# Second batch norm of a graph layer: scale moved into the matrix that turns the groups, beta into the rows

**Trace summary.** How to read it: one execution, slowest core, us unless ns; L and a number is a source line. 1 busy time by engine, 2 the same in 40 slices (tenths; PEclk the granted TensorE clock), 3 DMA queues, 4 the chain that set the end, 5 groups by cost and what they waited for, 6 DMA issues and landing times.

```text
span 227.7 us, 5165 instructions; the slowest of 8 cores (226.0 to 227.7 us)
## 1 busy us (share of the span) xinstructions
PE 213.6 (94%) x1359; PEld 132.6 (58%) x1359; DVE 183.8 (81%) x422; ACT 180.5 (79%) x322; POOL 64.4 (28%) x84
## 2 busy tenths in 40 slices
PE   6899999999999999999999999999999999999950
PEld 6866666666654344444444487775454767888720
DVE  1479999999999879999999585569886856857783
ACT  3399999999995999999999665278977777787543
POOL 2485767767681100000000069300000000000232
PEclk9999999999999999999999999999999999999995
DMA  4999754500081000000000000000000000000013
GB/s 119 247 295 312 204 151 86 181 4 0 1 273 55 0 1 0 0 1 3 0 0 0 0 1 4 0 3 1 0 0 4 0 3 1 0 4 0 0 50 138
DMA packets 6795, 12.21 MB, mean 54 GB/s; under 512 B 880, under 2 KB 2032, under 8 KB 6640
## 3 DMA queue, kind: packets, MB, share of 16 engines
q1 hardware_dynamic: 6480, 11.56, 17.4%
q10 hardware_dynamic: 288, 0.33, 0.4%
HBM read 10.83 MB, written 1.05 MB: 52 GB/s over the span
## 4 chain that ended last, share of the span: by engine, by line
PE 82%; DVE 6%; issue 4%; ACT 3%; POOL 2%; DMA 1%; DVEq 0%; ACTq 0%; POOLq 0%
PE ps L790 12%; PE ps L951 9%; PE ps L755 5%; PE ps L752 5%; PE ps L753 5%; PE ps L919 5%; PE ps L910 4%; PE ps L911 4%; PE ps L737 3%; PE ps L738 3%; PE ps L739 3%; PE ps L813 2%; PE ps L812 2%; PE ps L817 2%; PE ps L848 2%
## 5 line engine op out<-in xcount | busy, mean ns | idle before, releaser
L1153 ACT ACTIVATE store<-ps,gate_bias 128x256 f32<-128x256 f32 (+2 forms) x78 | 40.1, 563 | 8.6 <-PE ps L919 3.9
L1047 ACT ACTIVATE store<-ps 128x512 f32<-128x512 f32 x64 | 36.6, 599 | 2.8 <-PE ps L755 1.7
L1293 DVE BATCH_NORM_STATS2 chan_st<-store 128x6 f32<-128x512 f32 x58 | 37.4, 679 | 0.6 <-ACT store L1047 0.3
L1084 ACT ACTIVATE store<-store,bn_shift,bn_scale 128x1024 f32<-128x1024 f32 (+1 forms) x33 | 36.5, 1182 | 0.9 <-DVE bn_shift L1278 0.9
L790 PE MATMUL ps<-store,w_rows 128*128 128x512 f32 x64 | 30.3, 596 | 0.6 <-ACT store L1084 0.3
L652 POOL TENSOR_TENSOR ln_rstd<-ln_var,minus_half 128x4 f32<-128x4 f32 x7 | 7.2, 1023 | 78.1 <-DVE ln_minus_mean L1400 78.0
L911 PE MATMUL ps<-store,lstm 128*128 128x256 f16 (+5 forms) x102 | 24.9, 283 | 0.0
L910 PE MATMUL ps<-store,lstm 128*128 128x256 f16 (+5 forms) x102 | 24.6, 283 | 0.0
L951 PE MATMUL ps<-store,lstm_rows 128*128 128x256 f32 (+2 forms) x80 | 24.0, 443 | 0.0
L737 PE MATMUL ps<-ahat,half_ring 128*128 128x128 f16 x128 | 23.6, 222 | 0.1
L739 PE MATMUL ps<-ahat,half_ring 128*128 128x128 f16 x128 | 23.6, 222 | 0.0
(11 more groups left out here) (172 smaller groups left out, 469.9 us busy)
## 6 DMA issues: line engine op xcount, KB each, us to landing
x_ring<-x_nbd SPq DMA_DIRECT2D x14, 256.0 KB, 7.9
lstm_rows<-x_nbd SPq DMA_DIRECT2D x14, 256.0 KB, 6.3
rows<-x_nbd SPq DMA_DIRECT2D x4, 256.0 KB, 7.2
lstm_rows<-wih_t SPq DMA_DIRECT2D x1, 1024.0 KB, 7.7
lstm_rows<-whh_t SPq DMA_DIRECT2D x1, 768.0 KB, 9.2
out<-rows SPq DMA_DIRECT2D x2, 256.0 KB, 2.1
w_rows<-w_t SPq DMA_DIRECT2D x2, 128.0 KB, 7.1
out<-rows SPq DMA_DIRECT2D x2, 128.0 KB, 2.5
```

Of the source, the lines that this page charges most:

```text
L1047: nc.scalar.activation(store[:, h, c * BANK:(c + 1) * BANK], ps[:, product_bank(c, h), :], ACT.Copy)\
L1084: nc.scalar.activation(hidden, hidden, ACT.Relu, bias=bn_shift[:, h:h + 1], scale=bn_scale[:, h:h + 1])\
L1153: nc.scalar.activation(unit_act(n, gate), ps[:, u.banks[j], 0:u.cols], ACT.Tanh if gate == G else ACT.Sigmoid, bias=gate_bias[:, row:row + ...
L1293: nc.vector.bn_stats(chan_st[:, h, c, :], stored).then_inc(chan_stats, 1)
```

**Timings so far.**

| what | value |
|---|---|
| time, median of 3 (lowest to highest) | 228.76 us (228.17 to 229.59) |
| the profiled execution: its own time, its span | 229.48 us, 227.7 us |
| busy PE / DVE / ACT / POOL | 213.6 / 183.8 / 180.5 / 64.4 us |
| share of PE in the chain that ended last | 82% |
| granted clock of PE from 125.7 to 220 us | 1.00 |

**Task.**

```python
# layer 0, on x of 128 batches x 128 nodes x 128 features
agg = jnp.einsum('nm,bmd->bnd', A_hat, x).reshape(-1, d)
h   = relu(batchnorm(agg @ W1.T + b1, g1, be1))   # over all 16384 rows
z   = batchnorm(h @ W2.T + b2, g2, be2)           # the second batch norm
x   = layernorm(x + z)
# layer 1: two graph convolutions with adj (relu), four small LSTMs over
# windows of 1 to 4 nodes, then x = layernorm(x + h)

def batchnorm(x, gamma, beta):
    return (x - mean(x, 0)) * rsqrt(var(x, 0) + 1e-5) * gamma + beta
```

**Modification.** The statistics and the copy of each group are kept, but ScalarE's copy only adds b2 minus the mean. The scale, gamma times the reciprocal deviation, is put on the diagonal of a matrix by VectorE, and TensorE turns the groups by ordinary products with it in place of transposing ones with `ident`. GpSimd adds beta to the own rows of x, two groups ahead of each of the first batch norm's powers, and TensorE's additions wait for that. `be2_rows` and `z_diagonal` lie in buffers that are no longer used, beta comes by a load of its own, and the fillers behind the turning go from 7 to 2.

```diff
-START_BUSY, TURN_BUSY, FIRST_BUSY, LN_BUSY = 8, 4, 3, 7
+START_BUSY, TURN_BUSY, FIRST_BUSY, LN_BUSY = 8, 4, 3, 2
...
+        be2_rows, z_diagonal = off_diagonal, ahat
+        z_minus_mean = sb("z_minus_mean", [P, 1])
...
-                                (bg1_rows[:], bg1.broadcast_to([P, P]), ld_bg)),
+                                (bg1_rows[:], bg1.broadcast_to([P, P]), ld_bg),
+                                (be2_rows[:], be2.broadcast_to([P, P]), ld_be)),
...
+            def bias_rows(g):
+
+                wait_x(pool, FIRST_OWN + g)
+                nc.gpsimd.tensor_tensor(own_rows(g), own_rows(g), be2_rows[:].unsqueeze(1).broadcast_to([P, CB, P]),
+                                        ALU.add).then_inc(rows_biased, 1)
+
+            pool.wait_ge(ld_be, 16)
             for h in range(HALVES):
+                for g in range(GROUPS // HALVES * h, GROUPS // HALVES * (h + 1)):
+                    bias_rows(g)
                 batch_norm_power(h)
...
-                wait_x(pe, FIRST_OWN + g)
+                pe.wait_ge(rows_biased, g + 1)
                 nc.tensor.matmul(batches(ps[:, Z_BANKS[g], :]), ident[:], own_rows(g), start=True, stop=False)
 
             def turn_z(g):
 
                 pe.wait_ge(z_ready, g + 1)
+                pe.wait_ge(z_diagonal_done, 1)
                 for b in range(CB):
                     last = nc.tensor.matmul(batches(ps[:, Z_BANKS[g], :])[:, b, :], batches(zT[:, g, :])[:, b, :],
-                                            ident[:], start=False, stop=b == CB - 1, is_transpose=True)
+                                            z_diagonal[:], start=False, stop=b == CB - 1)
...
-            act.wait_ge(bn_ready, 2 * (HALVES + 1))
+            act.wait_ge(z_mean_done, 1)
             for g in range(GROUPS):
                 nc.scalar.activation(zT[:, g, :], ps[:, OUT_BANKS[(FIRST_OWN + g) % OUT_RING], :], ACT.Identity,
-                                     bias=bn_shift[:, HALVES:HALVES + 1], scale=bn_scale[:, HALVES:HALVES + 1])\
-                    .then_inc(z_ready, 1)
+                                     bias=z_minus_mean[:]).then_inc(z_ready, 1)
...
+                if k == HALVES:
+
+                    nc.vector.tensor_tensor(z_minus_mean[:], bias, bn_mean[:, cols], ALU.subtract)\
+                        .then_inc(z_mean_done, 1)
+                    return
...
             batch_moments(HALVES, late_st[:], b2_scaled[:], V_G2)
-            batch_affine(HALVES, V_G2, V_BE2)
+            dve.wait_ge(bn_rstd_done, HALVES + 1)
+            nc.vector.tensor_scalar(z_diagonal[:], ident[:], bn_rstd[:, HALVES:HALVES + 1], vec[:, V_G2:V_G2 + 1],
+                                    ALU.mult, ALU.mult).then_inc(z_diagonal_done, 1)
```

More of the change, by code:

```diff
@@ L38 @@
 GATES = 4
-V_B1, V_G1, V_BE1, V_B2, V_G2, V_BE2, V_BG0 = 0, 2, 4, 6, 7, 8, 9
-V_IH = 10
+V_B1, V_G1, V_BE1, V_B2, V_G2, V_BG0 = 0, 2, 4, 6, 7, 8
+V_IH = 9
 V_HH = V_IH + PERIODS * GATES
@@ L322, in build_program @@
     bg1 = dram("bg1", [1, P])
+    be2 = dram("be2", [1, P])
     wih_t = dram("wih_t", [P, PERIODS * BANK])
@@ L431, in build_program @@
         ps = ctx.enter_context(nc.psum_tensor("ps", [P, 8, BANK], F32))
-        ld_adj, ld_w1, ld_w2, ld_wg, ld_vec, ld_bg, ld_lstm = (
-            sem(f"ld_{n}") for n in ("adj", "w1", "w2", "wg", "vec", "bg", "lstm"))
+        ld_adj, ld_w1, ld_w2, ld_wg, ld_vec, ld_bg, ld_be, ld_lstm = (
+            sem(f"ld_{n}") for n in ("adj", "w1", "w2", "wg", "vec", "bg", "be", "lstm"))
         zeros_set, consts_done = sem("zeros_set"), sem("consts_done")
@@ L456, in build_program @@
         z_ready, z_turned = sem("z_ready"), sem("z_turned")
+        rows_biased, z_mean_done, z_diagonal_done = sem("rows_biased"), sem("z_mean_done"), sem("z_diagonal_done")
         ln_stats, ln_moments, ln_var_done, ln_rstd_done, ln_offset_done = (
@@ L1612 @@
     vectors = lay(np.concatenate([columns(a) for a in (
-        L0_gnn_b1, L0_gnn_g1, L0_gnn_be1, L0_gnn_b2, L0_gnn_g2, L0_gnn_be2, L1_gnn_bg0, L1_gnn_bih, L1_gnn_bhh)], 1))
+        L0_gnn_b1, L0_gnn_g1, L0_gnn_be1, L0_gnn_b2, L0_gnn_g2, L1_gnn_bg0, L1_gnn_bih, L1_gnn_bhh)], 1))
     shared = {
@@ L1618 @@
         "wg0": lay(L1_gnn_Wg0), "wg1": lay(L1_gnn_Wg1),
-        "vectors": vectors, "bg1": lay(L1_gnn_bg1).reshape(1, P),
+        "vectors": vectors, "bg1": lay(L1_gnn_bg1).reshape(1, P), "be2": lay(L0_gnn_be2).reshape(1, P),
         "wih_t": lstm_weights(L1_gnn_Wih), "whh_t": lstm_weights(lay(L1_gnn_Whh)[1:]),
```

**Predicted.** TensorE and one short relay were taken to bound the kernel around the change; -0.2 + 0.25 was summed as 0.0 to +0.1 us on 228.76 us, forecast as no change, 228.7 us, range 227.7 to 229.9 us.

**After the run.** The kernel now needs 0.81% more time.

| | before | after |
|---|---|---|
| time, median (lowest to highest) | 228.88 us (228.17 to 229.59) | 230.59 us (230.36 to 231.22) |
| ratio of the times, 95% interval | | 1.0081 (1.0064 to 1.0097) |
| busy PE / DVE / ACT / POOL | 213.6 / 183.8 / 180.5 / 64.4 us | 213.0 / 185.4 / 180.4 / 69.3 us |
| share of PE in the chain that ended last | 82% | 82% |

The change makes the kernel about 1.8 us slower: 0.8%, clear of the noise, and outside the forecast range.

What follows compares the result with a forecast made beforehand.

Steps and rivals of the forecast that it cites:

- GpSimd's additions fit into its idle time: Ahead of each of the first two powers: two additions of about 1.16 us fit GpSimd's idle 4.65 us, adding nothing.
- The way to slower that was named: GpSimd's additions take about 2.9 us beside VectorE's statistics, each pair overrunning by about 1.2 us, twice: 231.1 us; no own chance.
- ScalarE's earlier copy lets the turning start only 0.2 us earlier: Second batch norm: ScalarE's copy ends 0.6 us earlier, but TensorE adds rows until 129.2 us; gain about 0.2 us.
- group 0 pays 0.25 us for ordinary products: Turning of group 0, second batch norm: four ordinary products take 0.89 us where four transposes took 0.64; cost 0.25 us.
- the later groups wait for VectorE: Second batch norm: groups 1 to 3 turn by 132.8 us, group 1 by 131.0, ahead of VectorE; no added time.
- The milder way to slower: Second batch norm: TensorE's order, not VectorE, sets all four groups, costing 1.0 us, 229.7 us in all; no own chance.

**Why the forecast missed.**

The kernel got slower by 0.8% (ratio 1.0081, 1.0064 to 1.0097), where no change, 228.7 us and at most 229.9 us, was forecast. The main cause: GpSimd's second pair of additions starts right behind the power of the first batch norm, at the moment when VectorE needs its answer for scale and shift. Each of these two reads two tensors from SBUF, and each ended only with the addition that was then running: they took 0.84 us instead of 0.14, and 1.30 us instead of 0.22. ScalarE's first relu came 3.14 us after the power instead of 1.35, and the 1.8 us were never made up.

Point by point:

- That GpSimd's additions fit into its idle time and so cost nothing is the step that failed. There was time: GpSimd still idled 2.18 us behind the first pair and 4.88 us behind the second. But the second pair starts right behind a power whose answer VectorE waits for, and what VectorE does beside it was not looked at; the term stood at nothing and measured 1.8 us. With that pair let go only once scale and shift were written, the kernel took 229.36 us beside 229.24 of the kernel before (0.9996, 0.998 to 1.0012). With the additions alone put into the kernel before, it took 231.04 us (1.0057, 1.0038 to 1.0075).
- The way to slower that was named was that the additions take about 2.9 us each beside VectorE's statistics and overrun two idle gaps of GpSimd by 1.2 us each, 231.1 us in all. It had the right two engines and the wrong victim: the additions took 1.27 us each and the statistics 0.69 us as ever, and the tiny operations waited. The 2.9 us had no row behind it, and two overruns of 1.2 us do not follow from it, since of the two gaps only the first was 4.65 us and the second 5.53 us. That 231.1 us lies near the measured 230.59 is chance. With scale and shift rewritten to one tensor input each and per-partition scalars, and the additions left in place, neither waited and the kernel took 229.50 us (1.0014, 1.0004 to 1.0024).
- That ScalarE's earlier copy lets the turning start only 0.2 us earlier, since TensorE is still adding rows, had the right reason and too large a size. TensorE's additions ended at 129.31 us before and the turning began at 129.41, so only this wait of 0.10 us could go, and it went.
- That group 0 pays 0.25 us for ordinary products held: 0.91 us for four, where four transposing ones took 0.64. Together the two terms make +0.17 us, as the stage measured, where 0.0 to 0.1 was summed up. Behind the first graph product 0.13 to 0.19 us came back on every core (on core 0 it is 90.75 us from there to the end of the last scaled row before, 90.58 after); what gave it back was not traced.
- That the later groups wait for VectorE, so that their dearer turning is free, held: all 32 records take 3.73 us, and group 1's statistics start 1.43 us after group 0's as before. The milder way to slower, that TensorE sets all four groups, did not come. With the additions taken out (and beta left out with them), the rest of the change took 229.26 us (1.0001, 0.9987 to 1.0014).

The chain of waits does not show such a hold as a wait. VectorE is "busy" in it, with an operation on 128x1 values that has become six times as long. What gives it away is a group's mean time, compared between the two profiles form by form, and an end that coincides with an end on GpSimd.

**What to carry to other kernels.**

Before work is put on an idle GpSimd, ask not only whether it fits but what VectorE runs beside it. Here a VectorE operation with two tensors in SBUF waited for the end of the GpSimd addition beside it, though it handled one value per partition, and on a path through both engines that was paid in full. Keep long GpSimd operations away from the answer to a short one that VectorE waits for, by a wait for what VectorE writes; or give the short operations one tensor and per-partition scalars, which cost about 0.05 us each here in place of 1.8 us. An operation that can be written in either form is worth looking at first.

**What the hardware showed that was not expected.**

- The hold is taken operation by operation. Between the two additions of a pair VectorE's scale got through (it ended at 73.46, near the middle of 72.19 to 74.67), and its shift then waited for the second addition to its end. Two long additions in a row thus cost two holds, 0.70 and 1.08 us.
- The kernel before had such holds already, small enough to be missed. In the second half of the first batch norm VectorE's scale ran beside an addition of GpSimd and took 0.27 us, where it takes 0.14 or 0.16 alone, and the two end together (79.92 and 79.94 us), from its timeline of 70 to 81 us:

```profile
79.46 0.46 POOL L694 TENSOR_TENSOR u_bias<-bg_rows,u_bias 128x128 f32<-128x128 f32 x1
...
79.67 0.27 DVE L1276 TENSOR_TENSOR bn_scale<-vec,bn_rstd 128x1 f32<-128x1 f32 x1 [0.28 <-POOL bn_rstd L644]
```

- Not every GpSimd operation holds VectorE. GpSimd's power of one value per partition took 0.58 us, and VectorE's offset, with two tensors in SBUF, took 0.22 us inside it, as long as the shift takes alone. What sets the two cases apart was not tested.
- A turning float32 product shows one record and an ordinary one two: four took 0.64 us and 0.91 us on TensorE's chain.
- Where the additions of rows followed by turning left TensorE a wait of about 0.1 us before, they leave none after: the turning's first record starts 8 x 0.43 us after the first addition.
